# ScalarE's wait for the up scale and two low parts of x at the borders of a feed-forward stage

## The chip, the cores and the metric

The kernel runs on one core of a Trainium2 chip. The metric is the device time of one execution in microseconds; smaller is better. TensorE multiplies matrices, VectorE and ScalarE work elementwise and reduce, GpSimd does slower elementwise work and reductions over partitions, SyncE issues DMAs. In the profile they are called PE, DVE, ACT, POOL and SP.

## The reference

The program is one layer of an audio tower on x of shape (32, 750, 256): a strided convolution with a gate and a norm, an attention, and a quantised feed-forward network (FFN). The change touches the FFN alone:

```python
def act_qdq(x):
    scale = jnp.maximum(jnp.max(jnp.abs(x)) / qmax, 1e-12)
    return jnp.clip(jnp.round(x / scale), -qmax - 1.0, qmax) * scale
...
x = act_qdq(x)
up = act_qdq(x @ lpbq_dequant(w_up).T)
gate = act_qdq(x @ lpbq_dequant(w_gate).T)
sig = fixed_qdq_u16(jax.nn.sigmoid(gate))
gate = act_qdq(gate * sig)
o = act_qdq(gate * up)
return o @ lpbq_dequant(w_down).T
```

Each `act_qdq` needs the largest absolute value of a whole tensor before one element can be rounded.

## The kernel before

The FFN's products (`ffn_products`) run over 24 tiles of 500 tokens (`NFT`), in three passes of 24 units each (`UNITS` is 72): units 0 to 23 give the gate, units 24 to 47 the up product, of which only the maximum is taken, and units 48 to 71 the up product again, now rounded with the scale that the maximum gave. So three borders stand in the stage: its start, gate to up (units 23 to 27), and up to up again (units 47 to 51).

A unit is 6 tiles (`HT`) of 128 output rows, each 6 matmuls of 128x500: three passes over two halves of the 256 inputs, as x and the weights are each split into a high part, rounded to TensorE's format, and a low part, the difference. A unit's x lives in one of 3 slots (`SLOTS`), the tiles in 8 PSUM banks (`NB`), so TensorE begins a tile only when the tile eight before it has been taken out of its bank.

The split of unit m is made so: ScalarE writes the high part (L1302), waits until the low part of the unit before is there, and copies the integer x into `x_full` as fp32 (L1304); GpSimd subtracts the high part from `x_full` (L1371) and so gives the low part. For units 0 and 1 (`EARLY`) there is no copy; VectorE subtracts from the integer x itself (L1433). The text calls these parts high(m) and low(m).

The maxima over the partitions are made by GpSimd's partition all-reduce: g_pos and g_neg (L1378) behind the gate pass, p_all (L1382) for the largest gate times sigmoid, u_top (L1386) for the up scale. They stand in GpSimd's queue between the low parts: g_pos and g_neg ahead of low(27), p_all behind low(28), u_top behind low(49).

In the up pass ScalarE does a gate chain per tile (L1316 rounds the gate from DRAM, L1318 its sigmoid) and then a split of a later unit; VectorE runs a loop of, per tile, three maxima over PSUM (L1398), the sigmoid's rounding (L1404) and the gate product (L1409). That loop begins when p_all has given its scale. Tiles 21 to 23 (`LAG` is 3) are left for the last pass, where ScalarE per tile does the gate chain, the split and the take of the up product (L1324, `take_up`), and VectorE the rounding, the gate product, the output product (L1503) and its maximum (L1505). All orders are written out by hand; each engine works through its own list and waits on semaphores.

Of the kernel before, what the change touches and what calls it, by code (L numbers as in the profile page):

```python
# [25 lines left out]
F32, F32R = mybir.dt.float32, mybir.dt.float32r  # L26
# [1099 lines left out]
EARLY = 2  # L1126
ROWS_RING = 4
G_RING = 3
LAG = 3
# [36 lines left out]
def ffn_products(nc, dram, gu_w, x_int, x_max, sx, buf, x_in, s_3, s_u, o_top, o_far, o_in):  # L1166
# [6 lines left out]
    with ExitStack() as ctx:  # L1173
# [112 lines left out]
        def _(act):  # L1286
# [6 lines left out]
            def split(m):  # L1293

                if m < UNITS:
                    if m < NFT:
                        act.wait_ge(int_ready, m + 1)
                    wait(act, done, HT * (m - SLOTS + 1))
                    if m < EARLY:
                        act.activation(x_part[0][:, m], x_int[:, :, tokens(m)], ACT.Copy).then_inc(part_hi, 2)  # L1300
                        return
                    act.activation(x_part[0][:, m % SLOTS], x_int[:, :, tokens(m % NFT)], ACT.Copy).then_inc(part_hi, 1)  # L1302
                    wait(act, part_ready, m)
                    act.activation(x_full, x_int[:, :, tokens(m % NFT)], ACT.Copy).then_inc(part_hi, 1)  # L1304
# [50 lines left out]
            for n in range(NFT - LAG):  # L1355
                gate_chain(n)
                split(NFT + LAG + n + 2)
            act.wait_ge(u_scales, 4)
            for n in range(NFT):
                if n < LAG:  # L1360
                    gate_chain(NFT - LAG + n)
                split(2 * NFT + n + 2)
                take_up(n)

        @block.gpsimd
        def _(pool):
            def split(m):

                pool.wait_ge(part_hi, 2 * m + 2)
                wait(pool, done, HT * (m - SLOTS + 1))  # L1370
# [3 lines left out]
            for m in range(EARLY, NFT + 3):  # L1374
                split(m)
# [18 lines left out]
        def _(dve):  # L1394
            def up_max(n, i):
# [35 lines left out]
            for m in range(EARLY):  # L1431
                dve.wait_ge(part_hi, 2 * m + 2)
                dve.tensor_tensor(x_part[1][:, m], x_int[:, :, tokens(m)], x_part[0][:, m].bitcast(F32), ALU.subtract  # L1433
                                  ).then_inc(part_ready, 1)
# [29 lines left out]
            chain.step(dve.tensor_scalar(search[:], value[:], SURE, None, ALU.is_lt))  # L1464
            for i in range(HT // 2):
                up_max(2, i)

            search_tiles(dve, search_tile)
            dve.tensor_reduce(p_row[:], p_max[:], AXX, ALU.max).then_inc(p_row_ready, 1)
            dve.wait_ge(p_all_ready, 1)  # L1470
# [290 lines left out]
```

## Time and profile before

| what | us |
|---|---|
| median of 3 runs | 2240.2 (2240.11 to 2241.75) |
| the profiled execution, device time | 2237.83 |
| its span | 2236.1 |
| TensorE matmuls busy, all | 2149.9 (96%) |
| VectorE busy | 1730.8 (77%) |
| ScalarE busy | 969.4 (43%) |
| GpSimd busy | 850.6 (38%) |
| TensorE matmuls of the FFN products (L1515), 2592 of them | 594.7 |
| idle TensorE ahead of these | 21.0 |

The products run from 1404.7 to 2011.9 us of the span. A timeline row is an engine's work in order of time, with its idle time before and the instruction that ended it in brackets; an idle time is given to the releaser that came last by the profile. Granted clock is the share of TensorE's full speed. The share of busy time is a mean over the program; what a border costs is read from the rows at it.

### The profile page before, as it was taken

Reading aid. Unit: us, or ns where it says so; the run is one execution under the profiler, and the core shown is the slowest. Engines: PE = TensorE matmul, PEld = TensorE weight load, DVE = VectorE, ACT = ScalarE, POOL = GpSimd, SP = SyncE. Lnnn points to the kernel's source line nnn. Section 1 sums busy time; section 2 is a strip of 40 time slices with the busy share of each in tenths; the row PEclk is TensorE's granted clock in tenths of the full one; section 3 lists DMA queues with packets and bytes.
Section 4 is the critical chain, followed back from the end, with each engine's and each line's share of the span. In section 5 each row is a group of like instructions: output and inputs, shape, how many; then the busy total and the mean of one; then the engine's idle time right before and its main releaser. Section 6 shows DMA issues by size and latency. Waiting matters only on the chain. (4 is left out here: it accounts for less than half of the span.)

```text
span 2236.1 us, 28900 instructions
## 1 busy us (share of the span) xinstructions
PE 2149.9 (96%) x10868; PEld 1800.7 (81%) x10868; DVE 1730.8 (77%) x2406; ACT 969.4 (43%) x1217; POOL 850.6 (38%) x903
## 2 busy tenths in 40 slices
PE   7999999999999999789999997899999989997999
PEld 4777777777777777678888886788878868887999
DVE  8766666666666666798888885677789989997776
ACT  4211111111111111246556554677489976655554
POOL 2433333333333333264444442222233323223554
PEclk9999999999999999999999998999999999998999
DMA  4111111111111111412232222576647768768983
GB/s 138 54 42 42 42 42 42 42 42 42 42 42 42 42 42 35 122 46 84 87 101 84 84 91 92 191 254 250 240 168 287 283 251 306 279 245 303 309 304 106
DMA packets 88942, 298.35 MB, mean 133 GB/s; under 512 B 10562, under 2 KB 50754, under 8 KB 77282
## 3 DMA queue, kind: packets, MB, share of 16 engines
q1 hardware_dynamic: 88384, 296.22, 38.2%
q8 instruction: 87, 1.43, 0.3%
q14 instruction: 53, 0.43, 0.1%
q10 hardware_dynamic: 418, 0.26, 0.0%
HBM read 159.74 MB, written 136.70 MB: 133 GB/s over the span
## 5 line engine op out<-in xcount | busy, mean ns | idle before, releaser
L586 PE MATMUL bank<-conv_w,s_part 128*125 128x512 f32 x3840 | 894.5, 395 | 5.4 <-DVE s_part L536 4.5
L586 PEld LDWEIGHTS bank<-conv_w,s_part 128*125 128x125 f32 x3840 | 711.8, 185 | 188.1 <-DVE s_part L536 5.8
L1515 PE MATMUL ffn_pair<-x_part,gu_w 128*128 128x500 f32 x2592 | 594.7, 391 | 21.0 <-ACT ui L1324 8.8
L1515 PEld LDWEIGHTS ffn_pair<-x_part,gu_w 128*128 128x128 f32 x2592 | 488.5, 189 | 127.2 <-ACT ui L1324 9.6
L439 POOL TENSOR_TENSOR stream<-x_raw 128x252 f32<-128x252 f32 x320 | 220.6, 721 | 388.2 <-DVE s_part L536 352.7
L1371 POOL TENSOR_TENSOR x_part<-x_full,x_part 128x1000 fp32r<-128x1000 f32 x70 | 181.0, 2585 | 389.5 <-ACT x_full L1304 369.3
L390 ACT ACTIVATE s_part<-stream 128x1260 fp32r<-128x1260 f32 x64 | 80.4, 1257 | 419.6 <-PE bank L586 399.9
L536 DVE TENSOR_TENSOR s_part<-stream,s_part 128x1260 fp32r<-128x1260 f32 x64 | 94.1, 1471 | 193.8 <-ACT s_part L390 193.8
L1673 PE MATMUL down_bank<-down_w,o_part 128*125 128x256 f32 x1728 | 205.1, 281 | 14.5 <-DVE o_part L1661 14.5
L1673 PEld LDWEIGHTS down_bank<-down_w,o_part 128*125 128x125 f32 x1728 | 204.9, 187 | 14.9 <-DVE o_part L1661 14.9
L980 PE MATMUL bank<-qkv_w,xnT 128*125 128x256 f32 (+1 forms) x1152 | 214.7, 345 | 0.0
L980 PEld LDWEIGHTS bank<-qkv_w,xnT 128*125 128x125 f32 x1152 | 180.6, 189 | 28.5
L838 POOL TENSOR_TENSOR qk<-qk,inv_norm 125x1536 f32<-125x1536 f32 x32 | 90.2, 2818 | 195.2 <-DVE inv_norm L926 195.2
L1620 POOL TENSOR_TENSOR res<-res,h_rows 125x256 f32<-125x256 f32 x96 | 105.7, 1104 | 106.6 <-ACT res L1645 90.8
L1439 DVE TENSOR_REDUCE g_min<-g 128x1 f32<-128x3000 f32 x24 | 78.7, 3278 | 47.7 <-ACT g L1311 47.7
L376 ACT ACTIVATE y<-y 125x768 f32<-125x768 f32 x32 | 27.1, 846 | 184.7 <-DVE y L512 184.7
L1324 ACT ACTIVATE ui<-ffn_pair,f_u 128x1000 int16<-128x1000 f32 x72 | 77.2, 1090 | 66.0 <-PE ffn_pair L1515 55.1
L1503 DVE TENSOR_TENSOR g<-gs_rows,ui 128x3000 f32<-128x3000 int16 x24 | 103.7, 4319 | 0.8 <-ACT ui L1324 0.8
L1661 DVE TENSOR_TENSOR o_part<-gi,o_part 128x1500 fp32r<-128x1500 int16 x48 | 101.6, 2116 | 1.6
L1311 ACT ACTIVATE g<-ffn_pair 128x1000 f32<-128x1000 f32 x72 | 72.2, 1003 | 60.8 <-PE ffn_pair L1515 60.8
L782 ACT ACTIVATE xn<-h,a_shift,a_rstd 125x256 f32<-125x256 f32 x96 | 50.7, 592 | 109.1 <-POOL a_shift L850 109.1
L1047 PE MATMUL bank<-m_wo,qT 128*125 128x256 f32 x384 | 90.5, 386 | 1.3 <-DVE v L907 1.2
(183 smaller groups left out, 2799.5 us busy)
## 6 DMA issues: line engine op xcount, KB each, us to landing
g_dram<-g SPq DMA_DIRECT2D x24, 1500.0 KB, 5.8
g<-g_dram SPq DMA_DIRECT2D x24, 1500.0 KB, 6.3
o_dram<-g SPq DMA_DIRECT2D x21, 1500.0 KB, 5.9
x_raw<-in_xT SPq DMA_DIRECT2D x128, 187.5 KB, 2.5
h_dram<-h SPq DMA_DIRECT2D x64, 336.0 KB
h_rows<-h_dram SPq DMA_DIRECT2D x64, 336.0 KB
gs_dram<-gs SPq DMA_DIRECT2D x24, 750.0 KB, 3.9
gs_rows<-gs_dram SPq DMA_DIRECT2D x24, 750.0 KB, 7.4
```

Source lines behind the costliest of these rows:

```text
L439: ins = pool.tensor_tensor(stream[:, :, f], x_raw[:, k % 2, :, p:p + 3 * SL - 2:3], x_raw[:, k % 2, :, q:q + 3 * SL - 2:3], op)
L536: dve.tensor_tensor(s_part[1][:, k % 2], stream[:], s_part[0][:, k % 2].bitcast(F32), ALU.subtract).then_inc(s_lo, 1)
L586: mm = pe.matmul(conv_bank(s, i)[0:TOK], s_part[a_][:, c, ph, POS[i], grp:grp + TOK], conv_w[b_][:, w, POS[i]], start=(first and j == 0), ...
L838: pool.tensor_tensor(rows, rows, inv_norm[:, np_, :, None].broadcast_to([TOK, NH3, HD]), ALU.mult).then_inc(qkn_ready, 1)
L980: mm = pe.matmul(dst, xnT[a_][par][:, c, t * TOK:(t + 1) * TOK], qkv_w[b_][:, c, lo:hi], start=(c == 0 and i == 0), stop=(c == CH - 1 and ...
L1047: mm = pe.matmul(dst, qT[:, mp, c, t * TOK:(t + 1) * TOK], m_wo[:, c], start=(c == 0), stop=(c == CH - 1))
L1371: pool.tensor_tensor(x_part[1][:, m % SLOTS], x_full, x_part[0][:, m % SLOTS].bitcast(F32), ALU.subtract).then_inc(part_ready, 1)
L1503: dve.tensor_tensor(o[:, n % G_RING], gs_rows[:, n % G_RING], ui[:, n % 2], ALU.mult).then_inc(o_ready, 1)
L1515: mm = pe.matmul(dst, gu_w[a_][:, c, w0:w0 + 128], parts[b_][:, c], start=(c == 0 and i == 0), stop=(c == CH - 1 and i == 2))
L1620: pool.tensor_tensor(res[:, i % RES_RING, t], res[:, i % RES_RING, t], h2[:, i % H2_RING, t], ALU.add).then_inc(res_ready, 1)
L1661: dve.tensor_tensor(o_part[1][:, j % 2], oi[:, j % OI_RING], o_part[0][:, j % 2].bitcast(F32), ALU.subtract).then_inc(lo_ready, 1)
L1673: mm = pe.matmul(bank[k % NB][0:TOK, 0:D], o_part[a_][:, j % 2, c, e * TOK:(e + 1) * TOK], down_w[b_][:, c], start=(c == 0 and i == 0), st ...
```

## The change

Units 27 and 29 (`NFT + 3`, `NFT + 5`) join units 0 and 1 in a list `LOW_BY_VECTOR`: their low parts are made by VectorE, from the integer x, with no `x_full`. VectorE does unit 27 ahead of the maxima of unit 26 and unit 29 between the row maximum of p and the wait for p_all. GpSimd skips these units and waits in addition for the low part before its own. ScalarE does the gate chain of tile 21 and the split of unit 50 ahead of its wait for the up scale, which it had behind that wait.

```diff
-EARLY = 2
+LOW_BY_VECTOR = 0, 1, NFT + 3, NFT + 5
...
-                    if m < EARLY:
-                        act.activation(x_part[0][:, m], x_int[:, :, tokens(m)], ACT.Copy).then_inc(part_hi, 2)
+                    if m in LOW_BY_VECTOR:
+                        act.activation(x_part[0][:, m % SLOTS], x_int[:, :, tokens(m % NFT)], ACT.Copy).then_inc(part_hi, 2)
                         return
...
+            gate_chain(NFT - LAG)
+            split(2 * NFT + 2)
             act.wait_ge(u_scales, 4)
             for n in range(NFT):
-                if n < LAG:
-                    gate_chain(NFT - LAG + n)
-                split(2 * NFT + n + 2)
                 take_up(n)
+                if 0 < n + 1 < LAG:
+                    gate_chain(NFT - LAG + n + 1)
+                split(2 * NFT + n + 3)
...
             def split(m):
 
+                if m in LOW_BY_VECTOR:
+                    return
                 pool.wait_ge(part_hi, 2 * m + 2)
+                wait(pool, part_ready, m)
                 wait(pool, done, HT * (m - SLOTS + 1))
...
+            def split_low(m):
+                dve.wait_ge(part_hi, 2 * m + 2)
+                wait(dve, part_ready, m)
+                wait(dve, done, HT * (m - SLOTS + 1))
+                dve.tensor_tensor(x_part[1][:, m % SLOTS], x_int[:, :, tokens(m % NFT)], x_part[0][:, m % SLOTS].bitcast(F32),
+                                  ALU.subtract).then_inc(part_ready, 1)
+
...
             chain.step(dve.tensor_scalar(search[:], value[:], SURE, None, ALU.is_lt))
+            split_low(LOW_BY_VECTOR[2])
             for i in range(HT // 2):
                 up_max(2, i)
 
             search_tiles(dve, search_tile)
             dve.tensor_reduce(p_row[:], p_max[:], AXX, ALU.max).then_inc(p_row_ready, 1)
+            split_low(LOW_BY_VECTOR[3])
             dve.wait_ge(p_all_ready, 1)
```

GpSimd's list at the first border, before: the all-reduces (L1378, L1382, L1386) between the low parts; the rows named ISA alone set GpSimd up for what follows them.

```order
L1378 ISA g_pos<-g_row 128x1 [waits row_ready]
L1378 ISA g_neg<-g_neg_row 128x1 [waits row_ready]
L1371 ISA
L1371 TENSOR_TENSOR x_part_14467<-x_full,x_part_14466 128x1000 [waits prod_done,part_hi] x2
L1382 ISA
L1382 ISA p_all<-p_row 128x1 [waits p_row_ready]
L1371 ISA
L1371 TENSOR_TENSOR x_part_14467<-x_full,x_part_14466 128x1000 [waits prod_done,part_hi] x21
```

The same place after:

```order
L1383 ISA g_pos<-g_row 128x1 [waits row_ready]
L1383 ISA g_neg<-g_neg_row 128x1 [waits row_ready]
L1376 ISA
L1376 TENSOR_TENSOR x_part_14467<-x_full,x_part_14466 128x1000 [waits prod_done,part_ready,part_hi]
L1387 ISA
L1387 ISA p_all<-p_row 128x1 [waits p_row_ready]
L1376 ISA
L1376 TENSOR_TENSOR x_part_14467<-x_full,x_part_14466 128x1000 [waits prod_done,part_ready,part_hi] x20
```

One low part in place of two stands ahead of p_all, and 20 in place of 21 behind it. On VectorE, before, around the wait for p_all:

```order
L1469 TENSOR_REDUCE p_row<-p_max 128x1
L1472 TENSOR_TENSOR p_top<-p_all,p_pos 128x1 [waits p_all_ready]
L1474 TENSOR_SCALAR p_tmp<-p_top,s_g 128x1 [waits p_scales]
L1475 TENSOR_SCALAR s<-p_tmp 128x1 [waits p_scales]
L1476 RECIPROCAL p_tmp<-s 128x1 [waits p_scales]
```

After:

```order
L1480 TENSOR_REDUCE p_row<-p_max 128x1
L1404 TENSOR_TENSOR x_part_14467<-x_int,x_part_14466 128x1000 [waits prod_done,part_ready,part_hi]
L1484 TENSOR_TENSOR p_top<-p_all,p_pos 128x1 [waits p_all_ready]
L1486 TENSOR_SCALAR p_tmp<-p_top,s_g 128x1 [waits p_scales]
L1487 TENSOR_SCALAR s<-p_tmp 128x1 [waits p_scales]
```

The low part of unit 29, with its own three waits, now stands ahead of p_all's chain. On ScalarE, at the second border, before (tile 21's chain, unit 50's split, the takes of unit 48):

```order
L1316 ACTIVATE gi<-g,f_g 128x3000 [waits gs_ready,g_in0,u_scales]
L1318 ACTIVATE g<-gi,s_g 128x3000 [waits gi_ready]
L1302 ACTIVATE x_part_14466<-x_int 128x1000 [waits prod_done]
L1304 ACTIVATE x_full<-x_int 128x1000 [waits part_ready]
L1324 ACTIVATE ui<-ffn_pair,f_u 128x1000 [waits prod_done] x3
```

After:

```order
L1316 ACTIVATE gi<-g,f_g 128x3000 [waits gs_ready,g_in0]
L1318 ACTIVATE g<-gi,s_g 128x3000 [waits gi_ready]
L1302 ACTIVATE x_part_14466<-x_int 128x1000 [waits prod_done]
L1304 ACTIVATE x_full<-x_int 128x1000 [waits part_ready]
L1324 ACTIVATE ui<-ffn_pair,f_u 128x1000 [waits prod_done,u_scales]
L1324 ACTIVATE ui<-ffn_pair,f_u 128x1000 [waits prod_done] x2
```

The instructions stand as before; the wait for the up scale has moved from the first of them to the first take.

## Rows read from the trace of the kernel before

**Rows 1.** Timeline of TensorE, 1600:1650: start us, length us, instruction, [idle before]
```profile
1646.97 3.57 PE L1515 MATMUL ffn_pair<-x_part,gu_w 128*128 128x500 f32 x8 [2.41 <-POOL x_part L1371]
```
**Rows 2.** Timeline of TensorE, 1800:1850, the second border
```profile
1799.73 15.89 PE L1515 MATMUL ffn_pair<-x_part,gu_w 128*128 128x500 f32 x69
1822.73 18.95 PE L1515 MATMUL ffn_pair<-x_part,gu_w 128*128 128x500 f32 x72 [7.12 <-ACT ui L1324]
1843.37 6.83 PE L1515 MATMUL ffn_pair<-x_part,gu_w 128*128 128x500 f32 x29 [1.69 <-ACT ui L1324]
```
**Rows 3.** Timeline of GpSimd, 1600:1650: low parts of units 27 to 29, p_all
```profile
1624.47 2.33 POOL L1371 TENSOR_TENSOR x_part<-x_full,x_part 128x1000 fp32r<-128x1000 f32 x1 [7.09 <-PE ffn_pair L1515]
1627.95 2.36 POOL L1371 TENSOR_TENSOR x_part<-x_full,x_part 128x1000 fp32r<-128x1000 f32 x1 [1.15 <-ACT x_full L1304]
1636.03 0.38 POOL L1382 PARTITION_ALL_REDUCE p_all<-p_row  x1 [5.71 <-PE ffn_pair L1515]
1643.68 3.23 POOL L1371 TENSOR_TENSOR x_part<-x_full,x_part 128x1000 fp32r<-128x1000 f32 x1 [7.28 <-issue]
```
**Rows 4.** Timeline of VectorE, 1620:1640: maxima of unit 26, start of the loop
```profile
1622.89 2.31 DVE L1398 TENSOR_REDUCE u_max<-ffn_pair 128x1 f32<-128x1000 f32 x2
...
1637.58 1.20 DVE L1398 TENSOR_REDUCE u_max<-ffn_pair 128x1 f32<-128x1000 f32 x1
```
**Rows 5.** Groups by line, 1404:2020: count | busy us, mean ns | idle before
```profile
L1398 DVE TENSOR_REDUCE u_max<-ffn_pair 128x1 f32<-128x1000 f32 x72 | 83.8, 1194 | 1.6 <-PE ffn_pair L1515 1.3
```
**Rows 6.** Timeline of VectorE, 1649:1667: gate products and a rounding
```profile
1649.64 4.31 DVE L1409 SCALAR_TENSOR_TENSOR gs<-gi,f,si 128x3000 int16<-128x3000 int16 x1
...
1656.08 3.30 DVE L1404 TENSOR_SCALAR si<-g 128x3000 uint16<-128x3000 f32 x1
...
1660.41 3.33 DVE L1409 SCALAR_TENSOR_TENSOR gs<-gi,f,si 128x3000 int16<-128x3000 int16 x1
```
**Rows 7.** Timeline of ScalarE, 1800:1850: chain of tile 21, takes of unit 48
```profile
1814.22 2.80 ACT L1316 ACTIVATE gi<-g,f_g 128x3000 int16<-128x3000 f32 x1 [11.63 <-DVE f_u L1492]
...
1821.61 3.04 ACT L1324 ACTIVATE ui<-ffn_pair,f_u 128x1000 int16<-128x1000 f32 x3
```
**Rows 8.** Timeline of ScalarE, 1618:1636: copy for unit 28, high part of unit 29
```profile
1626.84 1.04 ACT L1304 ACTIVATE x_full<-x_int 128x1000 f32<-128x1000 int16 x1 [3.66 <-POOL x_part L1371]
...
1633.32 1.02 ACT L1302 ACTIVATE x_part<-x_int 128x1000 fp32r<-128x1000 int16 x1
```
**Rows 9.** Timeline of VectorE, 1400:1412: low part of unit 0
```profile
1403.41 1.20 DVE L1433 TENSOR_TENSOR x_part<-x_int,x_part 128x1000 fp32r<-128x1000 int16 x1 [2.33 <-ACT x_part L1300]
```
**Rows 10.** Timeline of GpSimd, 1800:1850: all-reduce for the up scale, low part of unit 50
```profile
1812.93 0.38 POOL L1386 PARTITION_ALL_REDUCE u_top<-u_row  x1 [7.51 <-PE ffn_pair L1515]
1821.98 5.26 POOL L1371 TENSOR_TENSOR x_part<-x_full,x_part 128x1000 fp32r<-128x1000 f32 x1 [8.67 <-ACT x_full L1304]
```
**Rows 11.** Timeline of VectorE, 1800:1835: rounding of tile 21
```profile
1819.94 1.72 DVE L1404 TENSOR_SCALAR si<-g 128x3000 uint16<-128x3000 f32 x1 [5.75 <-ACT g L1318]
```
**Rows 12.** Timeline of SyncE's DMA queue, 1800:1825: loads for the first output products
```profile
1811.81 3.14 SPq L1252 DMA_DIRECT2D gs_rows<-gs_dram  x3
```
**Rows 13.** DMA issues of the page: count, KB each, median us to landing
```profile
gs_rows<-gs_dram SPq DMA_DIRECT2D x24, 750.0 KB, 7.4
```
**Rows 14.** Timeline of VectorE, 1845:1865: an output product and its maximum
```profile
1861.49 3.28 DVE L1503 TENSOR_TENSOR g<-gs_rows,ui 128x3000 f32<-128x3000 int16 x1
1864.80 3.28 DVE L1505 TENSOR_REDUCE o_max<-g 128x1 f32<-128x3000 f32 x1
```
**Rows 15.** Timeline of GpSimd, 1845:1865: a low part beside them
```profile
1863.34 3.63 POOL L1371 TENSOR_TENSOR x_part<-x_full,x_part 128x1000 fp32r<-128x1000 f32 x1 [8.22 <-ACT x_full L1304]
```
**Rows 16.** Stretches: busy us (instructions) of PE, PEld, DVE, ACT, POOL; granted clock, DMA share, GB/s
```profile
1647.00:1650.60 3.60, 3.60 (x9) 2.92 (x10) 3.60 (x3) 3.60 (x2) 2.54 (x1) 0.53 0.52 153
1822.70:1826.90 4.20, 4.17 (x10) 3.39 (x11) 4.20 (x2) 4.20 (x3) 4.20 (x1) 0.50 0.26 106
...
1900.00:2000.00 100.00, 100.00 (x444) 82.93 (x443) 99.59 (x26) 60.51 (x61) 28.25 (x12) 1.00 0.79 287
```

More of the change, by code:

```diff
@@ L1372, in split @@
                                    ).then_inc(part_ready, 1)
-            for m in range(EARLY, NFT + 3):
+            for m in range(NFT + 3):
                 split(m)
@@ L1430, in _ @@
             dve.reciprocal(inv_x[:], sx[:]).then_inc(x_scales, 1)
[L1431 to L1434, printed above, removed]
+            for m in LOW_BY_VECTOR[0:2]:
+                split_low(m)
             for n in range(NFT):
```

## The prediction

> **What bounds the kernel now.** I read the TensorE timeline at the two borders of the FFN first, then, for each wait found there, the timeline of the engine that ended it. TensorE is the path in the gate pass and in the last up pass. At the border from the gate pass to the up pass its longest stop is 2.41 us, until GpSimd delivers the low part of unit 29 [rows 1]. At the border from the first to the second up pass it stops 7.12 us and then 1.69 us, both until ScalarE has taken an up result out of PSUM [rows 2]. Between the borders TensorE is not the path. The maximum over the up products (L1398) waited 1.6 us in all for its 72 instructions [rows 5], so VectorE ran without a gap from its loop start at 1637.58 [rows 4] to the up scale, and TensorE was held to it through the PSUM banks. A stop of TensorE at the first border therefore costs nothing by itself; what counts there is when VectorE's loop starts and how long it takes.
>
> The loop starts when p_all comes back from GpSimd. GpSimd's chain is: low(27) at 1624.47, low(28) at 1627.95, 5.71 us until p_all at 1636.03, and 7.28 us before the next low part at 1643.68 [rows 3]. These two gaps and the 7.09 us ahead of low(27) stand around every change between the all-reduce and the subtraction, whoever is ready. Inside the loop two instructions ran long: a gate product of 4.31 against 3.33, and a sigmoid rounding of 3.30 us [rows 6] against 1.72 [rows 11]. At the second border ScalarE was idle 11.63 us until the up scale and only then began the gate chain of tile 21, whose last rounding VectorE awaited for 5.75 us [rows 7, 11].
>
> **Border one: the low parts.** Low(27) leaves GpSimd. ScalarE no longer makes a full copy of x for it; VectorE makes it where its pair of maxima stood, at 1622.89 [rows 4], in 1.20 us, the length of the same instruction for unit 0 [rows 9]: it ends at 1624.09. ScalarE's copy for low(28) waits for that, so it starts at 1624.13 in place of 1626.84 [rows 8], and low(28) on GpSimd at 1625.24 in place of 1627.95 (GpSimd is free of the all-reduce since 1624.47 [rows 3], 0.77 us earlier). p_all and the loop start follow at the old distances: **2.71 us earlier**, p_all at 1633.32, loop at 1634.87.
>
> The added 1.20 us on VectorE delays two maxima of unit 26, but the third one waits for TensorE anyway, so p_row does not move. Low(29) on VectorE is an added wait: behind it stand the chain of p_all and the whole loop. It needs ScalarE's high part of unit 29, which was at 1633.32 and moves with the copy to 1630.61 [rows 8], so low(29) runs from about 1631.67 to 1632.87, 0.8 us before p_all's result (1633.73) could be used. Cost on the path: nothing; without that cover at most 1.20 us. Both subtractions run while GpSimd works on nothing, so no other engine holds memory against them.
>
> The two long instructions: GpSimd's subtraction and VectorE's gate product, rounding and output product exclude each other [rows 14, 15]: the output product began at 1861.49 and kept its 3.28 us, the subtraction that began at 1863.34 took 3.63 instead of 2.33 [rows 3], ending 2.2 us behind the product. The long gate product and rounding are the same with GpSimd first, because the low parts of units 29 to 31 came late. With 29 on VectorE, low(30) meets the first gate product as low(29) did, at the same distance from the loop start, and low(31) follows the next products in the later rhythm. I take both excesses as gone: 0.98 + 1.58 = **2.56 us**; bounds 0 and 2.56. Sum at the up scale: 5.27 us earlier. TensorE can follow: 444 matmuls in 100 us [rows 16] make a unit of 36 in 8.11 us, and the loop's units take over 8.2.
>
> A rule of the Trainium skill speaks against this part: "SBUF — State Buffer", section "Who interferes with whom", says that a VectorE instruction with two SBUF inputs contends with a GpSimd instruction that reads SBUF, and that whoever issues first blocks the other. Both new subtractions are of that kind; by that rule each could cost up to 2.33 us if a GpSimd subtraction met it. The trace agrees with the rule [rows 14, 15]; GpSimd has no subtraction at these two moments.
>
> **Border two: the gate chain ahead of the up scale.** The order on ScalarE stays; only the wait for the scale moves, from ahead of the gate chain of tile 21 to ahead of the first take of unit 48. The chain and the split of unit 50 (7.4 us from 1814.22 to the take at 1821.61 [rows 7]) then fill the 11.63 us of idle time. The scale is ready at 1814.22 − 5.27 = 1808.95; the first of three takes (3.04 us together) ends at 1810.0. TensorE, which stopped at 1799.73 + 15.89 = 1815.62 [rows 2], would stop at 1810.35: the 7.12 us are gone.
>
> What is late next is low(50). GpSimd gets the up scale's all-reduce in between, ending at 1813.31, and started low(50) 8.67 us later [rows 10], 0.2 us more than its input would have asked for; so I read 8.67 as the change-over here, with 7.09 and 7.28 [rows 3] as the lower end. From 1808.04 that gives 1816.7 (1815.1 to 1816.7). Meanwhile VectorE, which no longer waits 5.75 us, rounds (1.72 [rows 11]) and multiplies (3.33) from 1808.95 to about 1814.0, and the first output product can start: its input was requested from 1811.81 [rows 12], lands 7.4 us later [rows 13], 1819.2, now 1813.9. It holds GpSimd off until 1817.2, and low(50) ends 2.3 us later at 1819.5. If the input were late, GpSimd would go first and end at 1819.0; with both late, 1820.6.
>
> TensorE finishes unit 49 at 1810.35 + 24 matmuls = 1815.75 and waits 3.75 us. Its granted clock falls with such stops: 0.53 over 3.6 us after the 2.41 us stop, 0.50 over 4.2 us after the 7.12 us stop [rows 16], so 1.7 us or at least 2.1 us lost. I take 2.0, range 1.7 to 2.7. From 1819.55, 48 matmuls (unit 50 and two tiles of unit 51, 10.81) and 2.0 bring TensorE to 1832.36, at the place from which it went on at 1843.37 [rows 2]: **11.0 us earlier**. ScalarE reaches the take needed there by 1832.1 (after low(50): copy 1.0, three takes 3.0, gate chain and split of tile 23 7.4, one take 1.1), so the 1.69 us stop goes too, but with 0.3 us to spare. From there TensorE ran without a stop to its end, and VectorE is 11 us earlier too (1808.95 against 1819.94 [rows 11]). The down stage moves as a whole.
>
> **Sum.** 2237.83 us for the profiled execution (span 2236.1) less 11.0 is 2226.8. The median of the runs, 2240.2, stands 2.4 above that execution; on it, 2229.2. Bounds of this case: 1819.0 with 1.7 lost gives 11.8, 1820.6 with 2.7 gives 9.2: 2228.4 to 2231.0.
>
> **Rivals.**
> Short change-over. If it took the 5.71 us that it takes in the other direction [rows 3], GpSimd would be back at 1813.75, just ahead of the output product, and would go first: low(50) ends at 1816.1 and TensorE's stop there shrinks to 0.4. The bound is then ScalarE: takes until 1812.0, gate chain and split of tile 22 until 1819.4, takes until 1822.4, tile 23 until 1829.8, one take until 1830.9, a gain of 12.5, 2227.7 (up to 2 less if the clock falls in the new stop in unit 51). The three rows in this direction (7.09, 7.28, 8.67) [rows 3, 10] speak against it. "GPSIMD Engine Reference" of the Trainium skill, section "2.1 Instruction dispatch", says that the first call of a freshly loaded kernel pays about 6 us more; by that the time would be near this one.
> The long instructions stay: GpSimd's phase against VectorE is other than I think. 2.56 less: 2231.8.
> p_all hangs on TensorE, not on low(28): the profile puts its 5.71 us down to TensorE [rows 3]. Against it: p_row, its only semaphore, was there long before. 2.71 less: 2231.9. A change-over of 8.67 instead of 5.71 gives 3.0 less, 2232.2.
> Nothing arrives: border one gives nothing and TensorE waits at border two for low(50) as long as it waited for ScalarE (an all-reduce change-over of over 14 us): within 0.2%. Nothing in the trace is near it.
> Slower: the output product meets the subtraction just after it began in every unit of the last pass. Then a unit costs VectorE 3.28 + 2.33 + 3.28 = 8.89 [rows 3, 14], 0.78 over TensorE's 8.11; over 21 units 16.4 us, and 2229.2 + 16.4 = 2245.6. It decides from 0.52 us per unit on (11.0 / 21). For it: VectorE is busy for 99.59 of 100 us there [rows 16]. Against it: each such delay moves the next product later relative to the subtraction, so it shrinks.
>
> **How the numbers follow.** My forecast 0.62, short change-over 0.08, long instructions 0.09, p_all or its change-over 0.09, nothing 0.07, slower 0.05. The first four are faster by over 0.2% (4.5 us, about what a measurement of this kernel can tell from no change): 0.88; same 0.07; slower 0.05. The time is 2229.2; the range 2226.5 to 2233.0 takes in the first four cases with the spread of the runs (2240.11 to 2241.75).
>
> **What would show it.** Right: p_all about 2.7 us earlier and the loop without a gate product above 3.5 or a rounding above 2 us; the up scale 5.3 us earlier; no TensorE stop on ScalarE after it, but one of 3 to 5 us on GpSimd's low part, with the clock low behind it; VectorE at the end no later behind TensorE than now. Wrong: a stop of TensorE at unit 51, a subtraction on VectorE longer than 1.3 us, or low(29) ending after p_all.

## The result and the profile after

The changed kernel takes 2229.87 us, median of 5 runs (2229.36 to 2231.81), against 2240.2 (2237.85 to 2241.75, 5 runs) for the kernel before on the same chip: a ratio of 0.9954, with a 95% interval of 0.9943 to 0.9965. That is 10.3 us less; the forecast was 2229.2. The profiled execution took 2229.87 us, with a span of 2228.1 us; the one of before took 2237.83 and 2236.1. So the two profiles differ by 8.0 us, the medians by 10.3, since the profiled execution of before lay 2.4 below its median and this one lies on its own.

GpSimd's timeline at the first border answers to [rows 3]. Columns are start, length, instruction, and in brackets the idle time before it. Change-over is GpSimd's idle time between a subtraction and the all-reduce that follows it, or the other way round, where it isn't its input that it waits for.

```profile
1618.58 0.38 POOL L1383 PARTITION_ALL_REDUCE g_pos<-g_row  x1 [11.01 <-PE ffn_pair L1527]
1618.88 0.42 POOL L1383 PARTITION_ALL_REDUCE g_neg<-g_neg_row  x1
1627.12 2.35 POOL L1376 TENSOR_TENSOR x_part<-x_full,x_part 128x1000 fp32r<-128x1000 f32 x1 [7.82 <-ACT x_full L1304]
1635.49 0.38 POOL L1387 PARTITION_ALL_REDUCE p_all<-p_row  x1 [6.01 <-issue]
1643.18 3.22 POOL L1376 TENSOR_TENSOR x_part<-x_full,x_part 128x1000 fp32r<-128x1000 f32 x1 [7.32 <-PE ffn_pair L1527]
```

There is one subtraction between g_pos and p_all where there were two. But g_pos itself stands at 1618.58; in the kernel before it stood at 1616.66, 9.31 us behind GpSimd's last low part, and here 11.01. None of the low parts that moved stands ahead of it. VectorE's timeline there (answers to [rows 4, 9]):

```profile
1624.76 1.20 DVE L1404 TENSOR_TENSOR x_part<-x_int,x_part 128x1000 fp32r<-128x1000 int16 x1
...
1633.53 1.20 DVE L1404 TENSOR_TENSOR x_part<-x_int,x_part 128x1000 fp32r<-128x1000 int16 x1 [4.16 <-ACT x_part L1300]
1635.90 0.16 DVE L1484 TENSOR_TENSOR p_top<-p_all,p_pos 128x1 f32<-128x1 f32 x1 [1.17 <-POOL p_all L1387]
...
1637.04 1.20 DVE L1410 TENSOR_REDUCE u_max<-ffn_pair 128x1 f32<-128x1000 f32 x1
```

Low(27) and low(29) took 1.20 us each, and low(29) ended 1.17 us before p_all's result could be used. The loop starts at 1637.04, 0.54 us earlier than before. The second border: TensorE and its weight load, then GpSimd, then VectorE from the up scale on (answers to [rows 2, 10, 11]):

```profile
1799.79 18.24 PE L1527 MATMUL ffn_pair<-x_part,gu_w 128*128 128x500 f32 x79
1821.90 28.27 PE L1527 MATMUL ffn_pair<-x_part,gu_w 128*128 128x500 f32 x117 [3.87 <-POOL x_part L1376]
...
1834.28 1.89 PEld L1527 LDWEIGHTS ffn_pair<-x_part,gu_w 128*128 128x128 f32 x9 [0.41 <-ACT ui L1324]
...
1809.83 0.38 POOL L1391 PARTITION_ALL_REDUCE u_top<-u_row  x1 [7.50 <-PE ffn_pair L1527]
1819.56 2.29 POOL L1376 TENSOR_TENSOR x_part<-x_full,x_part 128x1000 fp32r<-128x1000 f32 x1 [9.34 <-issue]
...
1810.89 0.21 DVE L1504 TENSOR_SCALAR f_u<-u_tmp,sx 128x1 f32<-128x1 f32 x1
1811.13 1.72 DVE L1416 TENSOR_SCALAR si<-g 128x3000 uint16<-128x3000 f32 x1
1812.89 3.34 DVE L1421 SCALAR_TENSOR_TENSOR gs<-gi,f,si 128x3000 int16<-128x3000 int16 x1
1816.15 3.27 DVE L1515 TENSOR_TENSOR g<-gs_rows,ui 128x3000 f32<-128x3000 int16 x1
```

The 7.12 and 1.69 us stops on ScalarE are gone. One stop of 3.87 us on low(50) is left, and low(50) began 0.14 us after the first output product had ended. The granted clock behind the stop was 0.51, the lower of its two levels (1.2 GHz in place of 2.4), over 2.90 us in the profile's stretches (1821.90 to 1824.80), so 1.4 us were lost. VectorE goes straight on from the up scale to its rounding, without the 5.75 us wait. At unit 51's third tile (1834.28) only a weight load waited for ScalarE, 0.41 us.

TensorE's group for the FFN products, count | busy us, mean ns | idle before and by whom, over 1404 to 2020 us:

```profile
L1527 PE MATMUL ffn_pair<-x_part,gu_w 128*128 128x500 f32 x2592 | 591.7, 390 | 14.5 <-DVE x_part L1404 8.5 <-POOL x_part L1376 3.9 <-DVE u_max L1410 2.2
```

It was 594.7 and 21.0. The 8.5 us are the start of the stage, 3.9 the stop on low(50), and 2.2 two stops in the first border, which cost nothing as VectorE is the path there. So next to nothing is left for the last pass behind unit 50.

### The profile page after: what moved, and what is told of

It reads as the page before. It is cut to its first block and busy times, and to the rows that moved or that the text cites. A ratio compares the mean times of both kernels' runs of the same rounds, so it can differ in the third digit from the quotient of the medians.

```text
span 2228.1 us, 28903 instructions
## 1 busy us (share of the span) xinstructions
PE 2147.9 (96%) x10868; PEld 1799.9 (81%) x10868; DVE 1729.9 (78%) x2408; ACT 968.5 (43%) x1215; POOL 844.4 (38%) x901
## 5 line engine op out<-in xcount | busy, mean ns | idle before, releaser
L1376 POOL TENSOR_TENSOR x_part<-x_full,x_part 128x1000 fp32r<-128x1000 f32 x68 | 176.0, 2588 | 382.9 <-ACT x_full L1304 360.4
```

The source lines that it names most:

```text
L1376: pool.tensor_tensor(x_part[1][:, m % SLOTS], x_full, x_part[0][:, m % SLOTS].bitcast(F32), ALU.subtract).then_inc(part_ready, 1)
```

## The experiments

Each kernel was timed in 5 rounds (5 to 11 executions) beside the kernel before on the same chip. Ratios are to that kernel, with a 95% interval; "less" is the difference of the two medians.

| kernel | median us (range) | before, median us | less, us | ratio (95%) |
|---|---|---|---|---|
| the change, first | 2229.87 (2229.36 to 2231.81) | 2240.20 | 10.3 | 0.9954 (0.9943, 0.9965) |
| the change, again | 2231.69 (2228.52 to 2234.25) | 2240.84 | 9.2 | 0.9962 (0.9948, 0.9975) |
| low parts alone | 2234.57 (2233.66 to 2235.36) | 2239.93 | 5.4 | 0.9974 (0.9964, 0.9984) |
| moved wait alone | 2236.37 (2233.26 to 2238.83) | 2239.93 | 3.6 | 0.9983 (0.9974, 0.9992) |
| loads held until g_pos | 2228.86 (2226.97 to 2232.09) | 2239.93 | 11.1 | 0.9949 (0.9936, 0.9963) |
| loads spread | 2232.63 (2230.99 to 2235.69) | 2240.84 | 8.2 | 0.9967 (0.9956, 0.9978) |
| gs loads held | 2237.80 (2235.88 to 2240.16) | 2240.84 | 3.0 | 0.9987 (0.9978, 0.9996) |
| low(50) on VectorE | 2227.54 (2227.07 to 2228.97) | 2239.93 | 12.4 | 0.9945 (0.9931, 0.9959) |
| low(50) to low(52) on VectorE | 2228.00 (2227.63 to 2228.82) | 2240.84 | 12.8 | 0.9947 (0.9934, 0.9961) |
| low(28) in place of low(29) | 2227.79 (2225.58 to 2230.17) | 2240.51 | 12.7 | 0.9941 (0.9927, 0.9955) |
| the same, loads held | 2226.69 (2226.16 to 2227.68) | 2240.51 | 13.8 | 0.9938 (0.9925, 0.9952) |
| and low(50) to low(52) | 2224.05 (2222.86 to 2224.08) | 2240.51 | 16.5 | 0.9925 (0.9911, 0.9938) |
| and low(29) | 2222.47 (2220.97 to 2224.58) | 2239.55 | 17.1 | 0.9919 (0.9905, 0.9932) |

### Each half alone

The low parts alone: the changed kernel with ScalarE's wait back at its old place.

```diff
-            gate_chain(NFT - LAG)
-            split(2 * NFT + 2)
             act.wait_ge(u_scales, 4)
             for n in range(NFT):
+                if n < LAG:
+                    gate_chain(NFT - LAG + n)
+                split(2 * NFT + n + 2)
                 take_up(n)
-                if 0 < n + 1 < LAG:
-                    gate_chain(NFT - LAG + n + 1)
-                split(2 * NFT + n + 3)
```

> Only the low parts of units 27 and 29 go to VectorE; ScalarE's wait for the up scale stays where it was. My account of the changed kernel: VectorE's loop loses its two long instructions (2.56 us) and starts 0.5 to 2.7 us earlier, so the up scale is ready 3.1 to 5.3 us earlier, and the second border then stands as before, with stops of about 7.1 and 1.7 us until ScalarE has taken an up result. Time 3 to 5 us under the kernel before. Rival, that the ScalarE part brings all: within 1.5 us of the kernel before.

The moved wait alone: the kernel before with only ScalarE's edit (the same lines the other way round), and the low parts as they were.

```diff
-LOW_BY_VECTOR = 0, 1, NFT + 3, NFT + 5
+EARLY = 2
```

> Only ScalarE's wait for the up scale is moved; GpSimd makes the low parts as before. My account: the up scale is ready as before (within 0.5 us), the 7.1 us stop turns into one of 3.5 to 4.5 us until the low part of unit 50, the 1.7 us stop goes; 5.5 to 6.5 us under the kernel before. With the run of the low parts alone the two gains add up to that of the changed kernel, within 1.5 us. Rival, that the stop of 7.1 us only moves to the low part in full: within 2 us of the kernel before.

The first gave 5.4 us less, a little over what was expected, the second 3.6, less than expected. Together 9.0, against 10.3 and 9.2 for the whole change: the halves add, as near as the intervals tell. The timeline of TensorE with the low parts alone shows the old stops, 7.12 us to the digit and 1.36:

```profile
1819.18 19.28 PE L1525 MATMUL ffn_pair<-x_part,gu_w 128*128 128x500 f32 x72 [7.12 <-ACT ui L1324]
1839.82 10.45 PE L1525 MATMUL ffn_pair<-x_part,gu_w 128*128 128x500 f32 x45 [1.36 <-ACT ui L1324]
```

With the moved wait alone, TensorE stops on low(50) instead (first row), GpSimd's change-over ahead of it is the longest of all (second), and VectorE's two long instructions are there (third and fourth):

```profile
1829.86 20.34 PE L1517 MATMUL ffn_pair<-x_part,gu_w 128*128 128x500 f32 x82 [6.51 <-POOL x_part L1373]
...
1827.52 2.28 POOL L1373 TENSOR_TENSOR x_part<-x_full,x_part 128x1000 fp32r<-128x1000 f32 x1 [11.99 <-issue]
...
1651.88 4.34 DVE L1411 SCALAR_TENSOR_TENSOR gs<-gi,f,si 128x3000 int16<-128x3000 int16 x1
...
1658.36 3.26 DVE L1406 TENSOR_SCALAR si<-g 128x3000 uint16<-128x3000 f32 x1
```

So the stops on ScalarE belong to the wait, and the long instructions went with the low parts. The second half fell short by its stop of 6.51 us, where the prediction's sum had 3.75.

### What makes the change-over long

With the moved wait alone the first border is coded as in the kernel before, and its g_pos came 11.00 us after the last low part, where the profile of before had 9.31. And with low(50) on VectorE (below), where the first border is coded as in the changed kernel, it was 9.36. So the 11.01 in the changed kernel is no effect of the change. Nor was the input late: VectorE had written the later of the two rows that the all-reduces read at 1610.28 in the changed kernel, 8.3 us ahead of g_pos. What differs from p_all's 5.7 to 6.0 us? The stretches of the profile have the granted clock, the DMA share and GB/s in their last three columns. The change-over to g_pos in the kernel before:

```profile
1607.40:1616.60 9.20, 9.20 (x43) 7.61 (x42) 5.94 (x7) 0.00 (x0) 0.00 (x0) 1.00 0.98 400
```

In the changed kernel, to g_pos and to p_all:

```profile
1607.60:1618.50 10.90, 10.90 (x50) 9.04 (x49) 5.96 (x7) 0.00 (x0) 0.00 (x0) 1.00 1.00 403
1629.50:1635.45 5.95, 5.95 (x28) 4.94 (x27) 1.20 (x1) 5.92 (x4) 0.00 (x0) 1.00 0.01 3
```

The first three gate tiles are loaded (1500 KB each) just while GpSimd changes over to g_pos; at p_all the DMA engines are idle. One experiment held these loads on SyncE's queue:

```diff
+            sp.wait_ge(all_max, 2)
             for n in range(G_RING):
                 sp.wait_ge(top_seen, NFT - G_RING + n + 1)
```

> The changed kernel, with the loads of the first three gate tiles held until both gate all-reduces are done. In the changed kernel GpSimd went 11.01 us from its last low part to the all-reduce while the DMA engines were busy with these loads (share 0.9 to 1.0), and 6.01 us to the next all-reduce with idle DMA engines. If the DMA traffic lengthens the change-over, it is 5.7 to 6.5 us now, the gate scale comes 4 to 5 us earlier, and the up scale 2 to 5 us earlier: 2225 to 2228 us. If the change-over is 9 to 11 us by itself at this place, or follows the last gate tile's maximum, nothing moves there: 2229 to 2231, or above if a gate tile comes late for its chain.

The time, 2228.86, is not to be told from the changed kernel's. Its GpSimd timeline says why:

```profile
1616.11 0.38 POOL L1384 PARTITION_ALL_REDUCE g_pos<-g_row  x1 [5.92 <-issue]
...
1627.43 2.34 POOL L1377 TENSOR_TENSOR x_part<-x_full,x_part 128x1000 fp32r<-128x1000 f32 x1 [10.60 <-PE ffn_pair L1528]
```

The change-over to g_pos is 5.92 us. The loads then ran into the change-over back, which took 10.60 with a DMA share of 0.92 (with the moved wait alone it was 7.08, at 0.04). From the end of the last low part (1610.19 here, 1607.57 in the changed kernel) to p_all it is 25.6 us where it was 27.9: of the 5.1 us won on the way in, 2.8 went on the way back. Two more kernels put loads elsewhere; beside them the changed kernel was run again, unedited, as a yardstick.

> The changed kernel once more, as the yardstick of this group. My theory: GpSimd's change-over into the all-reduce of g_pos is long because the first gate-tile loads fill the DMA queues at that moment, so it is again between 9.3 and 11.1 us and the loop of VectorE starts only 0 to 1 us earlier than in the kernel before; 2229 to 2231 us. Rival, a single unlucky execution: about 6 us here, the loop 2.7 us earlier.

That run had 11.10 us ahead of g_pos, and 11.57 ahead of low(50), 2.4 us after the output product had ended. Spreading the loads over both all-reduces:

```diff
             for n in range(G_RING):
+                if n == 0:
+                    sp.wait_ge(all_max, 2)
+                if n == 1:
+                    sp.wait_ge(p_all_ready, 1)
```

> The changed kernel, with the load of gate tile 0 held until the all-reduces of g_pos and g_neg are done and those of tiles 1 and 2 until p_all is done. Theory: without DMA traffic the change-over into g_pos is 5.7 to 6.1 us and, with one load in place of three, the one back 7.1 to 9 us; VectorE's loop starts 3 to 5 us earlier and carries it to the up scale: 2225 to 2227.5. Rival: the gate tile lands too late for ScalarE's first chain, and the loop waits for it; no gain, 2229 to 2232.

The change-over was 5.86 and the loop started at 1633.63, 4.0 us before that of the yardstick. But the time, 2232.63, went with the rival, in another form: gate tile 1 came too late for ScalarE, so that the split of unit 30 and VectorE's second rounding waited. A gate product of 4.67 us and a rounding of 3.64 were back, and the loop took 177.4 us where the changed kernel's takes 172.4. ScalarE's row, then TensorE's, then VectorE's:

```profile
1639.04 2.80 ACT L1320 ACTIVATE gi<-g,f_g 128x3000 int16<-128x3000 f32 x1 [9.31 <-DMA g<-g_dram]
...
1653.38 8.66 PE L1531 MATMUL ffn_pair<-x_part,gu_w 128*128 128x500 f32 x36 [1.88 <-DVE u_max L1414]
...
1647.45 4.67 DVE L1425 SCALAR_TENSOR_TENSOR gs<-gi,f,si 128x3000 int16<-128x3000 int16 x1
```

At the second border the first three gs loads were held until low(50) was there:

```diff
                 if n == NFT - LAG - 1:
+                    sp.wait_ge(part_ready, 2 * NFT + LAG)
                     for c in range(G_RING):
                         load_gs(c)
```

> The changed kernel, with the three loads of gs rows for the first output products held back on SyncE's queue until low(50) is there, so that the DMA engines are nearly idle while GpSimd changes over from the all-reduce of u_top to the subtraction. Theory (DMA traffic lengthens the change-over): 7.1 to 8.5 us in place of 9.34, low(50) no longer behind an output product, TensorE's stop on it 1.5 to 3 us in place of 3.87; the first output product comes later, which costs only if VectorE can't catch up; 2226.5 to 2230. Rival (the change-over or the place behind the output product is set by something else): stop and change-over as in the changed kernel, 2229 to 2232.

One row of GpSimd, two of TensorE, one of VectorE:

```profile
1815.62 2.30 POOL L1377 TENSOR_TENSOR x_part<-x_full,x_part 128x1000 fp32r<-128x1000 f32 x1 [7.15 <-PE ffn_pair L1528]
...
1817.98 11.34 PE L1528 MATMUL ffn_pair<-x_part,gu_w 128*128 128x500 f32 x48 [1.70 <-POOL x_part L1377]
...
1855.96 34.38 PE L1528 MATMUL ffn_pair<-x_part,gu_w 128*128 128x500 f32 x139 [5.24 <-ACT ui L1325]
...
1822.10 3.35 DVE L1516 TENSOR_TENSOR g<-gs_rows,ui 128x3000 f32<-128x3000 int16 x1 [7.61 <-DMA gs_rows<-gs_dram]
```

The change-over and the stop came as the theory says, 7.15 and 1.70 us. The price was misjudged: VectorE's first output product waited 7.61 us for its input, three stops on ScalarE's takes followed (1.92, 2.67, 5.24), and 6.1 us were lost against the yardstick. The first output product had no slack. Neither expected range (up to 2230, up to 2232) took in that time.

### Without GpSimd at the second border

Low(50) was given to VectorE, between u_row and the wait for the up scale; then also low(51) and low(52), behind the first output maximum and the second output product.

```diff
             dve.tensor_reduce(u_row[:], u_max[:], AXX, ALU.max).then_inc(u_row_ready, 1)
+            split_low(LOW_BY_VECTOR[4])
             dve.wait_ge(u_all_ready, 1)
...
+                if n == 1:
+                    split_low(LOW_BY_VECTOR[6])
                 dve.wait_ge(o_ready, n + 1)
...
+                if n == 0:
+                    split_low(LOW_BY_VECTOR[5])
```

> The changed kernel, with the low part of unit 50 made by VectorE too, between the row maximum of the up products and the wait for their all-reduce. The stop of 3.87 us on GpSimd goes in any case. My account of the second border: ScalarE's chain is as late as that stop was (its take at 1834.3 ended within 0.1 us of TensorE's need), so TensorE stops 5 to 7 us in unit 51 in its place; the time is within 1.5 us of the changed kernel. Rival, that GpSimd's change-over is the only limit there: the 3.87 us and the low clock behind it come back, 4 to 5.5 us under the changed kernel.

> The changed kernel, with the low parts of units 50, 51 and 52 made by VectorE too: 50 ahead of the wait for the up scale, 51 behind the maximum of the first output tile, 52 behind the second output product. ScalarE then makes no copy of x for them, 1.0 us less in its chain for each. Theory (with low(50) on VectorE, ScalarE's chain of takes, gate chains and splits is the bound of the second border): the stops on ScalarE's takes shrink by 1 to 2 us against the kernel with low(50) alone, 2225.5 to 2228. Rival (VectorE is the bound there, or the two added 1.2 us land on its path): 2227.5 to 2230.

The first is 12.4 us less than before, 2.1 to 3.2 better than the change (its five runs lie below all five of the change's first; the intervals of the ratios overlap). Both accounts missed: one had stops of 5 to 7 us on ScalarE and a time within 1.5 us of the change, the other no such stops and 4 to 5.5 us gained. The stop on GpSimd is gone, and TensorE stops on ScalarE instead, 0.64, 1.93 and 0.36 us:

```profile
1810.91 8.40 PE L1528 MATMUL ffn_pair<-x_part,gu_w 128*128 128x500 f32 x36 [0.64 <-ACT ui L1324]
1821.24 9.96 PE L1528 MATMUL ffn_pair<-x_part,gu_w 128*128 128x500 f32 x36 [1.93 <-ACT ui L1324]
1831.56 28.77 PE L1528 MATMUL ffn_pair<-x_part,gu_w 128*128 128x500 f32 x126 [0.36 <-ACT ui L1324]
```

The second, meant to shorten ScalarE's chain, gave 12.8: nothing more that can be told. Its stops were 0.64, 0.99, 1.00 and 1.21 us, more in sum but in smaller pieces; the granted clock is 1.00 over 1812.80 to 1850.00, where with low(50) alone it was 0.64 over the 4.80 us from 1821.20.

### Without the change-over back and forth

If GpSimd has no subtraction between g_pos and p_all, it need not change over there at all. So VectorE made low(28) in place of low(29):

```diff
-LOW_BY_VECTOR = 0, 1, NFT + 3, NFT + 5
+LOW_BY_VECTOR = 0, 1, NFT + 3, NFT + 4
...
-            for i in range(HT // 2):
-                up_max(2, i)
+            up_max(2, 0)
+            up_max(2, 1)
+            split_low(LOW_BY_VECTOR[3])
+            up_max(2, 2)
```

> The changed kernel, with VectorE making the low part of unit 28 (between the second and third maximum of unit 26) in place of that of unit 29. GpSimd then has no subtraction between the all-reduces of g_pos and p_all, so it changes over neither back nor forth there. Theory (p_all hangs on low(28) by way of these two change-overs, 7.8 and 6.0 us): p_all comes within 1 us behind p_row, about 1631 in place of 1635.5, the loop 4 to 5 us earlier, 2224 to 2226.5. Rival (p_all hangs on TensorE or the gate chain of tile 0 isn't ready earlier): loop start as in the changed kernel, 2229 to 2232.

GpSimd's rows, then VectorE's:

```profile
1617.54 0.38 POOL L1383 PARTITION_ALL_REDUCE g_pos<-g_row  x1 [10.01 <-issue]
1617.83 0.42 POOL L1383 PARTITION_ALL_REDUCE g_neg<-g_neg_row  x1
1629.53 0.35 POOL L1387 PARTITION_ALL_REDUCE p_all<-p_row  x1 [11.27 <-DVE p_row L1482]
...
1629.26 0.17 DVE L1482 TENSOR_REDUCE p_row<-p_max 128x1 f32<-128x24 f32 x1
...
1631.06 1.20 DVE L1410 TENSOR_REDUCE u_max<-ffn_pair 128x1 f32<-128x1000 f32 x1
```

The all-reduce of p_all follows p_row at once, and the loop starts 6.0 us earlier than in the changed kernel, 1.0 of it because g_pos came earlier in this execution. That p_all hung on low(28) by way of two change-overs, and not on TensorE, is shown by this. The time, 12.7 less, is 1.3 us above the range that was expected. Two things took from the 6.0 us: the two long instructions came back (4.34 and 3.34 us), as low(29) to low(31) are GpSimd's again, so that the up scale was ready only 3.35 us earlier (1807.54 against 1810.89); and the change-over ahead of low(50) took 11.41 us, with a stop of 5.93 in place of 3.87. With the gate loads held until g_pos and g_neg are done, there is no change-over behind them for the loads to lengthen:

> The same, and the three first gate-tile loads wait on SyncE's queue until the all-reduces of g_pos and g_neg are done. Theory (DMA traffic lengthens a change-over, and there is none left behind g_pos for the loads to lengthen): change-over into g_pos 5.7 to 6.1 us, no change-over until p_all; p_row is then bound by TensorE's third tile pair of unit 26 (1628.4 in the earlier run with held loads), the loop starts at about 1630, 6 to 7 us earlier than in the changed kernel; 2222.5 to 2225. Rival: TensorE or a late gate tile becomes the bound of the loop, 2225 to 2228.

The change-over to g_pos was 5.81, the loop started at 1629.58, and TensorE ran through the border with no stop; 13.8 less. That is 1.7 us above the expected range; the same long instructions took 2.6, and the stop on low(50) was 4.70. With low(50) to low(52) as well:

> The same, with the low parts of units 50, 51 and 52 on VectorE too, as in the run that had these alone. Theory (the two borders are independent and their gains add): 1.9 to 2.3 us less than without them, 2220.5 to 2223. Rival (TensorE, which now comes later behind VectorE, is the bound at the second border, and nothing is added): 2222.5 to 2226.

2224.05 is 2.6 below the run without them, on the same chip: the gains of the two borders add. The last kernel put low(29) back on VectorE, ahead of the wait for p_all:

```diff
             dve.tensor_reduce(p_row[:], p_max[:], AXX, ALU.max).then_inc(p_row_ready, 1)
+            split_low(LOW_BY_VECTOR[4])
             dve.wait_ge(p_all_ready, 1)
```

> The kernel with six low parts on VectorE (27, 28, 50, 51, 52 and the held gate loads), with that of unit 29 there as well, ahead of the wait for p_all. In the run without it a gate product of 4.35 and a rounding of 3.31 us were back, 2.6 us over their usual lengths. Theory (they are GpSimd's low parts of units 30 and 31 coming too late for the rhythm, and go with one subtraction less behind the change-over): both are 3.3 and 1.7 us, the loop starts up to 0.7 us later and takes 172.4 in place of 175.0; 1.5 to 2.5 us less, 2221.5 to 2223. Rival (they come from the change-over of p_all being late, or from the phase that an earlier loop start sets, whoever makes low(29)): long instructions stay, 2223.5 to 2225.

GpSimd's rows, then VectorE's:

```profile
1630.05 1.29 POOL L1388 PARTITION_ALL_REDUCE p_all<-p_row  x1 [13.95 <-DVE p_row L1483]
1638.74 3.18 POOL L1377 TENSOR_TENSOR x_part<-x_full,x_part 128x1000 fp32r<-128x1000 f32 x1 [7.40 <-ACT x_full L1305]
1647.37 2.75 POOL L1377 TENSOR_TENSOR x_part<-x_full,x_part 128x1000 fp32r<-128x1000 f32 x1 [5.44 <-ACT x_full L1305]
...
1644.58 3.33 DVE L1422 SCALAR_TENSOR_TENSOR gs<-gi,f,si 128x3000 int16<-128x3000 int16 x1
...
1652.78 3.33 DVE L1422 SCALAR_TENSOR_TENSOR gs<-gi,f,si 128x3000 int16<-128x3000 int16 x1
```

In the loop no gate product or rounding is long any more: each subtraction shown begins while a gate product is running, and it is the subtraction that takes longer (3.18 and 2.75 us where 2.35 is usual). The loop takes 172.4 us where it took 175.0. The median is 2222.47, 17.1 us less than before; that it is below the run without low(29) is not told by the intervals (the two ran on different chips), but the shorter loop is seen in the trace. This version beats both kernels.

## Why the prediction was right in size, and where a step of it failed

**Border one, the low parts.** The step that failed is "p_all and the loop start follow at the old distances: 2.71 us earlier", which measured 0.54 between the two profiles. What it rests on held: counted from g_pos, low(28) on GpSimd began after 8.54 us in place of 11.29, 2.75 sooner. But it took for granted that g_pos stays at 1616.66. It came 1.92 us later, 1.70 of it by its longer change-over, and p_all's change-over was 0.30 longer: 2.75 − 1.92 − 0.30 = 0.53. The runs show in its place that the change-over to g_pos took 9.31 to 11.10 us in the nine profiles with the gate loads beside it, and short and long ones come with either code of this border: 9.31 and 11.00 with that of before, 9.36 to 11.10 with that of the change. Between profiles with like change-overs the forecast distance is there. At 11.0 us the loop starts at 1639.82 with the moved wait alone and at 1637.04 in the change, 2.78 earlier. At 9.3 to 9.4 us it starts at 1637.58 in the kernel before and at 1634.81 with low(50) on VectorE, 2.77 earlier. The rows are VectorE's with the moved wait alone, then GpSimd's and VectorE's with low(50) on VectorE:

```profile
1639.82 1.20 DVE L1400 TENSOR_REDUCE u_max<-ffn_pair 128x1 f32<-128x1000 f32 x1
...
1616.39 0.38 POOL L1383 PARTITION_ALL_REDUCE g_pos<-g_row  x1 [9.36 <-issue]
...
1634.81 1.20 DVE L1410 TENSOR_REDUCE u_max<-ffn_pair 128x1 f32<-128x1000 f32 x1
```

So the lost 1.9 us are of the two executions, not of the change: the one of before had the shortest change-over of the nine. What sets it within that range is not shown.

**The two long instructions.** 2.56 us were predicted; the loop from its start to the end of its last maximum took 174.95 us before and 172.39 after, 2.56 less, with no gate product above 3.6 us and no rounding above 2 in it. The runs with low(29) back on GpSimd show them again, and the last run without them. That it hangs on when GpSimd's subtractions come, as the prediction has it, and not on who makes low(29), is shown by the run with spread loads: there low(29) is VectorE's, but low(30) began only at 1646.61, and both were long. At the up scale the sum was 3.09 us between the two profiles (1813.98 to 1810.89) where 5.27 were forecast; between the moved wait alone and the change it was 5.32 (1816.21 to 1810.89).

**The two added subtractions** cost what was said: 1.20 us each, and low(29) ended 0.76 us before the all-reduce of p_all began (1634.73 and 1635.49). Where a low part on VectorE met an all-reduce, in the last kernel, p_all took 1.29 us in place of 0.35. The Trainium skill's "SBUF — State Buffer", "Who interferes with whom", was weighed against this part. The rule agrees with the trace, but it strikes that other instruction; in the change, GpSimd was at nothing at these two moments.

**Border two.** The order of events was as written: low(50) behind the output product, one stop on it (3.75 forecast, 3.87 measured), no stop of TensorE at unit 51, though its weight load waited 0.41 us for ScalarE's take there. Low clock cost 1.4 us, not 2.0. From the up scale to unit 51's third tile it is 23.4 us where it was 29.4 (1843.37 − 1813.98 before, 1834.28 − 1810.89 after): 6.0 us, where the forecast had 11.0 − 5.27 = 5.7. That the stop came out so near is in part luck. The change-over, 8.67 in the sum, was 9.34 and ended just as the output product did. It took 10.7 to 12.0 us in five other runs with the loads on, where low(50) began 1.4 to 2.6 us after the output product had ended; the stop was then 4.7 to 6.5 us. One of the five is the changed kernel itself, run again (GpSimd, then TensorE):

```profile
1822.37 2.28 POOL L1376 TENSOR_TENSOR x_part<-x_full,x_part 128x1000 fp32r<-128x1000 f32 x1 [11.57 <-issue]
...
1824.70 15.47 PE L1527 MATMUL ffn_pair<-x_part,gu_w 128*128 128x500 f32 x59 [6.10 <-POOL x_part L1376]
```

The rival of a short change-over (5.71 us) fell: the shortest one back to a subtraction, with the gs loads held, was still 7.15 at this border. The Trainium skill's "GPSIMD Engine Reference", "2.1 Instruction dispatch", has about 6 us for a first call; that agrees with the way into the all-reduce (5.7 to 6.0 us with idle DMA) but not with the way back (6.7 to 7.6 with little traffic).

**Down stage.** It was to move as a whole; from the start of its first matmul to that of its last it took 205.9 us after and 204.9 before. In the fourteen profiles here this length lies between 204.8 and 206.1, though no edit touches that stage, so the difference of 1.1 us between 9.1 at the end of the products and 8.0 in the whole is the execution.

**The other rivals.** P_all did not hang on TensorE, as the run with no subtraction ahead of it shows. The slower case is there in part: from the eighth output product to the twenty-first each is held up by a subtraction that began just before it, and takes 4.9 us in place of 3.27:

```profile
1900.69 4.91 DVE L1515 TENSOR_TENSOR g<-gs_rows,ui 128x3000 f32<-128x3000 int16 x1
```

The argument that such delays shrink did not hold; they stay. But the kernel before has them too, from the ninth or tenth product on, and they cost nothing: the products around this row follow each other at 8.14 and 8.16 us, near TensorE's 8.11 for a unit, and TensorE has no idle time there.

**Sum.** In the profiles 9.1 us arrived at the end of the products, not 11.0: 2.2 us were missing at the up scale, by the change-over to g_pos above all, and border two gave 0.3 more than forecast. The forecast was set on the median, 2.4 above the profiled execution, and this execution of before had been a quick one at just that place; so the first median agrees with 2229.2 within 0.7. The second timing, 2231.69, lies 2.5 above it. By the halves the low parts are rightly sized (5.4 us against 5.27) and the moved wait is too large (3.6 against 5.7): the term of the change-over ahead of low(50), 8.67 us, is too short for most executions seen. That last point is argued from the profiles, and the 95% interval of the moved wait alone reaches up to 5.8 us.

## What to carry to other kernels

An idle time that stands around an engine's change of work, whoever is named as its releaser, can be a cost of its own; a step moved off an engine is worth most where it takes away a change in both directions, not only the step. Before taking a wait's length as fixed, look at what the DMA engines do in it, and place large loads where no such change is waiting, and where no engine waits for the load either: both prices were paid here. And compare the profiled execution with the median, and with a second profile, before taking its distances as the program's.

## What the runs showed of the hardware that was not expected

GpSimd's change-over depends on DMA traffic. Into an all-reduce it took 5.71 to 6.04 us in every row at the first border with idle DMA engines (share under 0.05), and 9.31 to 11.10 us in nine rows with the gate loads beside it (share 0.98 to 1.00). Holding the loads brought it from the one range into the other in all five runs that did so. Back to a subtraction it took 6.7 to 7.6 us with little traffic (share up to 0.35), 9.35 with one of the loads beside it (share 0.50, loads spread), and 10.60 with all three (share 0.92). At the second border it took 7.15 in the one quiet run (share 0.16), 8.67 and 9.45 with the loads beside it but no output product (the kernel before and the low parts alone, share 0.87 and 0.83), and 9.0 to 12.0 with both; whether the output product adds to it is not shown. The Trainium skill's page "GPSIMD Engine Reference", section "1.1 Terminology", says that loadable kernel libraries come into GpSimd's instruction memory by DMA. That would explain the dependence, but no row here shows such a transfer: the profile has 0 GB/s over the change-over from 1607.45 to 1613.20 with the gate loads held and no subtraction ahead of p_all.
